# Keys and values of the second and third attention computed inside the sweeps of the attention ahead of them

**Profile.** How to read it: one execution, slowest core, us unless ns; L and a number is a source line. 1 busy time by engine, 2 the same in 40 slices (tenths; PEclk the granted TensorE clock), 3 DMA queues, 4 the chain that set the end, 5 groups by cost and what they waited for, 6 DMA issues and landing times.

```text
span 3156.5 us, 56669 instructions
## 1 busy us (share of the span) xinstructions
PE 3041.5 (96%) x18432; PEld 1131.8 (36%) x18432; DVE 438.2 (14%) x1290; ACT 2547.7 (81%) x2960; POOL 196.5 (6%) x715
## 2 busy tenths in 40 slices
PE   6799999999989989999999999899899999999999
PEld 3432222322233532322332323666522222322256
DVE  3600000100012420000110001644300000100012
ACT  3489999999963269999999998332299999999963
POOL 2000000000000000000000000200000000000000
PEclk9989999999989989999999999999999999999999
DMA  6811111111140011111111113110011111111110
GB/s 190 235 34 37 37 37 36 37 38 37 37 110 0 1 33 37 38 37 37 60 43 38 38 37 93 38 56 1 1 35 37 37 37 43 57 38 37 37 39 7
DMA packets 147561, 146.31 MB, mean 46 GB/s; under 512 B 17512, under 2 KB 100956, under 8 KB 147436
## 3 DMA queue, kind: packets, MB, share of 16 engines
q1 hardware_dynamic: 141552, 142.57, 14.6%
q10 hardware_dynamic: 5884, 2.08, 0.3%
HBM read 115.21 MB, written 29.57 MB: 46 GB/s over the span
## 4 chain that ended last, share of the span: by engine, by line
PE 92%; DVE 4%; issue 1%; SPq 1%; POOL 1%; ACT 1%; DMA 1%; ACTq 0%; DVEq 0%; POOLq 0%
PE PS L2124 39%; PE PS L2143 32%; PE PS L740 5%; PE PS L725 5%; PE PS L727 2%; PE PS L1036 2%; PE PS L1022 1%; SPq L1511 1%; PE PS L1961 0%; PE PS L1023 0%; PE PS L1071 0%; PE PS L1971 0%; PE PS L2038 0%; PE PS L2104 0%; PE PS L2110 0%
## 5 line engine op out<-in xcount | busy, mean ns | idle before, releaser
L1897 ACT ACTIVATE probs<-PS 128x1024 f32<-128x1024 f32 x2496 | 2276.3, 1417 | 26.0 <-PE PS L2143 22.3
L2124 PE MATMUL PS<-probs,vr 128*32 128x512 f32 (+1 forms) x9984 | 1328.3, 604 | 1.9 <-DVE accs L2363 1.9
L2143 PE MATMUL PS<-qs,kr 35*128 35x512 f32 (+2 forms) x4992 | 1109.0, 492 | 6.6 <-ACT probs L1897 3.5
L2143 PEld LDWEIGHTS PS<-qs,kr 35*128 35x128 f32 x4992 | 459.9, 184 | 1278.0 <-ACT probs L1897 1101.1
L763 ACT ACTIVATE probs<-PS 128x512 f32<-128x512 f32 x192 | 114.5, 597 | 272.4 <-PE PS L725 144.3
L1731 POOL COPY vr<-vs 128x72 f32 (+1 forms) x624 | 157.7, 253 | 2793.0 <-PE PS L2124 2453.4
L2124 PEld LDWEIGHTS PS<-probs,vr 128*32 128x32 f32 x9984 | 197.4, 108 | 321.7 <-issue 213.9
L2363 DVE COPY accs<-PS 128x512 f32<-128x512 f32 x12 | 8.3, 692 | 1301.2 <-PE PS L2110 1301.2
L740 PEld LDWEIGHTS PS<-wide,probs 128*128 128x128 f32 x1280 | 151.5, 194 | 17.5 <-issue 16.7
L740 PE MATMUL PS<-wide,probs 128*128 128x128 f32 x1280 | 153.8, 277 | 0.5 <-DVE kf L798 0.5
L2361 DVE TENSOR_TENSOR PS<-PS,stair 128x256 f32<-128x256 f32 x64 | 25.3, 430 | 659.5 <-PE PS L2143 659.5
(11 more groups left out here) (299 smaller groups left out, 1152.5 us busy)
## 6 DMA issues: line engine op xcount, KB each, us to landing
kr<-key_pieces SPq DMA_DIRECT2D x1248, 64.0 KB
key_pieces<-kparts SPq DMA_DIRECT2D x36, 288.0 KB, 4.5
kr<-mask_strips SPq DMA_DIRECT2D x624, 4.0 KB
key_pieces<-probs SPq DMA_DIRECT2D x32, 288.0 KB, 4.8
vs<-values SPq DMA_DIRECT2D x2, 3672.0 KB, 16.9
values<-v_next SPq DMA_DIRECT2D x9, 432.0 KB, 5.5
values<-probs SPq DMA_DIRECT2D x8, 432.0 KB, 5.2
accs<-in_ctx SPq DMA_DIRECT2D x12, 192.0 KB, 4.3
```

Source lines behind the costliest of these rows:

```text
L1897: sc.activation(prob[n % RING][:, :, q0:], PS[:, bank:bank + 2, q0:], ACT.Exp, scale=SCALE).then_inc(p_ready, 1)
L2124: last = te.matmul(PS[32 * j:32 * j + 32, 7, q0:], vr[s.buf(c)][:, at_v:at_v + 32], prob[(n + j // 2) % RING][:, j % 2, q0:], start=fresh, ...
L2143: last = te.matmul(o, kr[b][own, p, :], qs[own, T8 // 2 * s.hh + p, 512 * s.qh + q0:512 * s.qh + 512], start=True, stop=True)
```

**Starting point.**

| what | value |
|---|---|
| device time, median of 3 | 3157.87 us |
| device time of the profiled execution | 3158.26 us |
| its span in the profile | 3156.5 us |
| TensorE matmul busy, whole span | 3041.5 us (96%) |
| ScalarE busy | 2547.7 us (81%) |
| VectorE busy | 438.2 us (14%) |
| exponentials (L1897) | 2496, busy 2276.3 us |
| 80 to 120 us, first stage: TensorE, VectorE, ScalarE busy | 31.86, 20.60, 16.63 us of 40 |
| the same stretch: DMA share, moved | 0.90, 246 GB/s |
| 160 to 200 us, the attention begins: granted clock | 0.74 of full speed |
| 240 to 300 us, in a sweep: TensorE, ScalarE busy | 60.00, 60.00 us of 60 |
| the same stretch: DMA share, moved | 0.11, 37 GB/s |

**Reference program.**

```
for a in (L0, L1, L3):
    K = ctx @ Wk[a] + bk[a]          # 6404 x 128
    V = ctx @ Wv[a] + bv[a]          # 6404 x 128
    x = x + tanh(g_xattn) * (softmax(q K' / sqrt(8)) V) @ Wo[a]
    x = x + tanh(g_ffn) * feed_forward(norm(x))
```

**Modification.** The first stage keeps the keys and values of the first attention alone. The turned tile is stored to memory (`turned_context`) by a queue that GpSimd starts. In three of the four sweeps of the first attention, the second attention's keys, values and key norms are computed from the stored tiles, and in those of the second attention the third's: 51 items (17 tiles, each with an item "keys", "values" and "norms") spread over 45 rounds, one or two to a round, each put in behind a chunk on TensorE, through bank 6. VectorE does what ScalarE did for them before. TensorE's and SyncE's loops over the rounds are unrolled in these sweeps. The diff, cut to its core:

```diff
+LATER_SWEEPS = (0, 1, 3)
+LATER_ITEMS = [(kind, j) for j in range(NTILE) for kind in ("keys", "values", "norms")]
+LATER_ROUNDS = len(LATER_SWEEPS) * (ROUNDS_S - 1)
...
+def later_items(w, i):
+
+    if w % NSW not in LATER_SWEEPS or w >= 2 * NSW:
+        return []
+    k = LATER_SWEEPS.index(w % NSW) * (ROUNDS_S - 1) + i - 1
+    n = len(LATER_ITEMS)
+    return [(w // NSW + 1, q) for q in range(k * n // LATER_ROUNDS, (k + 1) * n // LATER_ROUNDS)]
...
+        ct_later = [c_T0[:, :], c_in0[:, :, :].rearrange("p c d -> p (c d)")[:, 0:TW]]
+        v_later = [kf[:, TC * H * VC * i:TC * H * VC * (i + 1)].rearrange("p (c h v) -> p c h v", c=TC, h=H) for i in range(2)]
...
+        def later_place(a, q):
+
+            kind, j = LATER_ITEMS[q]
+            return kind, j, len(LATER_ITEMS) * (a - 1) + q, USES[j % 2] * (a - 1) + j // 2
+
+        def later_pe(pe, a, q):
+
+            te = nc.tensor
+            kind, j, n, use = later_place(a, q)
+            if n:
+                pe.wait_ge(v_ev, NTILE + n)
+            if kind == "keys":
+                pe.wait_ge(c_loaded[j % 2], 16 * (PREP_LOADS[j % 2] + use + 1))
+                last = te.matmul(PS[:, 6, 0:TW], wk[:, a, :], ct_later[j % 2], start=True, stop=True)
+            elif kind == "values":
+                for c in range(TC):
+                    last = te.matmul(PS[:, 6, c * P:c * P + P], ct_later[j % 2][:, c * P:c * P + P], wv5[:, a, :], start=True, stop=True)
+            else:
+                pe.wait_ge(rows_ready, NTILE * (a - 1) + j + 2)
+                last = te.matmul(PS[32 * a:32 * a + 32, 6, 0:TW], head_of[:, :], ksq[:, 0, :], start=True, stop=True)
+            last.then_inc(gram_mm, 1)
+
+        def later_dve(dve, chain, a, q):
+
+            v = nc.vector
+            kind, j, n, use = later_place(a, q)
+            dve.wait_ge(gram_mm, NTILE + n + 1)
+            if kind == "keys":
+                if use:
+                    dve.wait_ge(later_k_out[j % 2], STORES * use)
+                high, low = kparts[:, 0, :, j % 2, :], kparts[:, 1, :, j % 2, :]
+                keys = PS[:, 6, 0:TW].rearrange("p (c k) -> p c k", c=TC)
+                chain(v.tensor_scalar(high, keys, bqk[:, 1, a:a + 1], None, ALU.add))
+                v.scalar_tensor_tensor(low, keys, bqk[:, 1, a:a + 1], high, ALU.add, ALU.subtract).then_inc(v_ev, 1)
+                v.tensor_tensor(ksq[:, 0, :].rearrange("p (c k) -> p c k", c=TC), high, high, ALU.mult).then_inc(rows_ready, 1)
+            elif kind == "values":
+                if use:
+                    dve.wait_ge(later_v_out[j % 2], 16 * use)
+                v.tensor_tensor(v_later[j % 2][:, :, :, 0:HD], PS[:, 6, 0:TW].rearrange("p (c h d) -> p c h d", c=TC, h=H),
+                                b5[:, a, :].rearrange("p (h d) -> p h d", h=H).unsqueeze(1).to_broadcast([P, TC, H, HD]), ALU.add).then_inc(v_ev, 1)
+            else:
+                v.reduce_max(kmax[32 * a:32 * a + 32, j:j + 1], PS[32 * a:32 * a + 32, 6, 0:TW], X_AXIS).then_inc(v_ev, 1)
+
+        def later_load(sp, j):
+
+            sp.dma_start(ct_later[j % 2], ct_scr[j]).then_inc(c_loaded[j % 2], 16)
+
+        def later_sp(sp, a, q):
+
+            kind, j, n, use = later_place(a, q)
+            if kind != "norms":
+                sp.wait_ge(v_ev, NTILE + n + 1)
+            if kind == "keys":
+                for c in range(PARTS):
+                    for e in range(2):
+                        sp.dma_start(key_scr[TC * j:TC * j + TC, a, e, c].rearrange("c d t k -> (d t) c k"),
+                                     kparts[HALF * e:HALF * e + HALF, c, :, j % 2, :].bitcast(F32)).then_inc(later_k_out[j % 2], 16)
+            if kind == "values":
+                sp.dma_start(v_scr[:, TC * j:TC * j + TC, a - 1, :], v_later[j % 2].rearrange("p c h v -> p c (h v)")).then_inc(later_v_out[j % 2], 16)
+                if j + 2 < NTILE:
+                    later_load(sp, j + 2)
...
                 for c, done in enumerate((k_act, k_low)):
-                    sp.wait_ge(done, at(j, off, 3, 3))
+                    sp.wait_ge(done, at(j, off, 1, 1))
                     for e in range(2):
-                        sp.dma_start(key_scr[bass.ds(at(j, off, TC, 0), TC), :, e, c].rearrange("c a d t k -> (d t) (c a) k"),
-                                     kparts2[b][HALF * e:HALF * e + HALF, c].bitcast(F32).rearrange("p c a k -> p (c a) k")).then_inc(k_out[b], 16)
+                        sp.dma_start(key_scr[bass.ds(at(j, off, TC, 0), TC), 0, e, c].rearrange("c d t k -> (d t) c k"),
+                                     kparts2[b][HALF * e:HALF * e + HALF, c, :, 0, :].bitcast(F32)).then_inc(k_out[b], 16)
                     if ahead and c == 0:
                         sp.wait_ge(gram_mm, at(j, off, 1, 1))
                         load_ctx(j, off + UNROLL, ahead)
-                sp.wait_ge(v_ev, at(j, off, TC, TC))
-                sp.dma_start(v_scr[:, bass.ds(at(j, off, TC, 0), TC), :, :].rearrange("p c m v -> p (c m v)"),
-                             v_next2[b].rearrange("p c m h v -> p (c m h v)")).then_inc(v_out[b], 16)
...
+                def later_stores(s, c):
+
+                    rounds = range(ROUNDS_S - 2, ROUNDS_S) if c is None else [c // TC - 2] if c % TC == TC - 1 and 3 <= c // TC < ROUNDS_S else []
+                    for i in rounds:
+                        for n, q in later_items(s.w, i):
+                            later_sp(sp, n, q)
...
+            def k_step(j, off):
+
+                pool.wait_ge(ct_ready, at(j, off, 1, 1))
+                g.dma_start(ct_scr[bass.ds(at(j, off, 1, 0), 1), :, :].rearrange("o p k -> p (o k)"), c_T[off % 2]).then_inc(ct_out[off % 2], 16)
...
-                for a in range(3):
-                    act.wait_ge(k_ps, at(j, off, 3, a + 1))
-                    if a == 0 and not first:
-                        act.wait_ge(kn_ps, at(j, off, 1, 0))
-                    keys = PS[:, 1 + a, 0:TW].rearrange("p (c k) -> p c k", c=TC)
-                    sc.activation(kparts2[b][:, 0, :, a, :], keys, ACT.Identity, bias=bqk[:, 1, a:a + 1])
-                    sc.activation(ksq[:, a, :], PS[:, 1 + a, 0:TW], ACT.Square, bias=bqk[:, 1, a:a + 1]).then_inc(k_act, 1)
-                    if a == 0 and not last:
-                        rows(j, off + 1, first)
+                act.wait_ge(k_ps, at(j, off, 1, 1))
+                if not first:
+                    act.wait_ge(kn_ps, at(j, off, 1, 0))
+                keys = PS[:, 1 + b, 0:TW]
+                sc.activation(kparts2[b][:, 0, :, 0, :], keys.rearrange("p (c k) -> p c k", c=TC), ACT.Identity, bias=bqk[:, 1, 0:1])
+                sc.activation(ksq[:, 0, :], keys, ACT.Square, bias=bqk[:, 1, 0:1]).then_inc(k_act, 1)
+                if not last:
+                    rows(j, off + 1, first)
 
             def rows(j, off, first=False):
 
                 act.wait_ge(ct_ps, at(j, off, 1, 1))
                 if not first:
-                    act.wait_ge(v_ps, at(j, off, TC, -TC))
+                    act.wait_ge(v_ps, at(j, off, 1, -1))
+                    buffer_out(act, ct_out, 16, j, off)
...
             def k_step(j, off, first=False, last=False, before_last=False):
                 b = off % 2
                 pe.wait_ge(ct_ready, at(j, off, 1, 1))
-                for a in range(3):
-                    if not first:
-                        pe.wait_ge(k_low, at(j, off, 3, a - 2))
-                    te.matmul(PS[:, 1 + a, 0:TW], wk[:, a, :], c_T[b], start=True, stop=True).then_inc(k_ps, 1)
+                if not first:
+                    pe.wait_ge(k_low, at(j, off, 1, 0))
+                te.matmul(PS[:, 1 + b, 0:TW], wk[:, 0, :], c_T[b], start=True, stop=True).then_inc(k_ps, 1)
                 if not last:
                     rows(j, off + 1, before_last)
                 if first:
                     pe.wait_ge(wv_in, 16 * 3)
                 else:
                     norms(j, off - 1)
+                if not first:
+                    pe.wait_ge(v_ev, at(j, off, 1, 0))
                 for c in range(TC):
-                    if not (first and c < 2):
-                        pe.wait_ge(v_ev, at(j, off, TC, c - 1))
-                    te.matmul(PS[:, 4 + (off + c) % 2, 0:3 * D], c_T[b][:, c * P:(c + 1) * P], wv5[:, 0:3, :].rearrange("p a d -> p (a d)"),
-                              start=True, stop=True).then_inc(v_ps, 1)
+                    ins = te.matmul(PS[:, 4 + b, c * D:c * D + D], c_T[b][:, c * P:(c + 1) * P], wv5[:, 0, :], start=True, stop=True)
+                ins.then_inc(v_ps, 1)
...
-                    if s.w % NSW == 2:
+                    if s.w % NSW == 2 or a < 2:
                         for i in range(1, ROUNDS_S):
+                            items = later_items(s.w, i)
                             for c in range(TC):
                                 for g in range(2):
                                     scores(i * TC + c, g)
                                     values(s, i * TC + c - 1, g)
```

(80 more changed lines are left out.)

36 lines of the change are left out of this document (20 added, 16 removed).

**Effect.** Change in run time: -0.94%.

The changed kernel takes 3124.15 us, the median of 4 runs (3120.54 to 3128.37), beside 3154.58 us for the kernel before, the median of its 4 runs (3148.89 to 3158.18). The ratio is 0.9906, with a 95% interval of 0.9887 to 0.9925: faster by 30 us.

What follows compares the result with a forecast made beforehand. It took no engine to fill the first stage's 7.30 us tile, with DMA nearly full, and ScalarE's exponentials to pace the sweeps. 3157.87 - 45 + 4 gave about 3117 us, 8 in 10 within 3102 to 3138.

Steps and rivals of the forecast that it cites:

- The first stage: Ahead of the first attention: 3.0 us less per tile over 15 steady steps, 45 us, all on the path.
- The new tile: First stage: 4.3 us per tile, with TensorE about 3.4 us and the queue's four small key stores and load 4 us.
- The saving of 3.0 us a tile: First stage: a tile falls from 7.30 to 4.3 us, counted over 15 steady steps.
- The feared store of the turned context: First stage: named as less certain; issued by GpSimd, it must land before its buffer is reused two tiles later; no size.
- ScalarE as the limit of the sweeps: Sweeps: exponentials set 1.83 us per half chunk; TensorE, needing 1.66, has 0.17 us to spare, 1.0 per round of six.
- the 4 us allowed for the items: Sweeps: single items of 0.2 to 0.9 us should be absorbed, rounds with two nearly so; 4 us allowed.
- the one idle of ScalarE, 1.5 us: Sweeps of the kernel before: over 70 us with five foreign insertions ScalarE idled once, taken as evidence for absorption.
- The rival: Sweeps: items delay every exponential behind them, all 61 us, giving 3174 us; no own chance, slower overall 0.04.

Runs made afterwards that it cites:

- in thirds: The changed kernel with the keys' product and the values' products put in as single 128-column parts behind separate half chunks: 3129.62 us, ratio 0.9914 to the kernel before.
- in halves: The changed kernel with keys as two 192-column products, values as two products and one, pieces spread evenly: 3110.71 us, ratio 0.9863 to the kernel before.
- less stored: The kernel before, computing everything in the first stage but storing one attention's keys, without the later stores and loads of values: 3144.05 us, one run.
- the first stage alone: The changed kernel without items in the sweeps or the two loads of values; later attentions read the first one's keys: 3098.01 us, ratio 0.9818.

**Why the prediction was right in its total and wrong in one term.**

It forecast 3117 us (3102 to 3138) where 3124 us were measured, faster as expected, by 30 us instead of 41.

**The main cause.** The first stage, which runs alone ahead of the first attention, needs 4.18 us for a context tile in its steady part instead of 7.30, and the first exponential starts at 117.85 us instead of 165.31. These 47.5 us are all of the gain; 17.4 us are given back in the sweeps. With the work in the sweeps left out, the kernel took 3098 us, and sweeps 1, 3, 5 and 7 had their old lengths to 0.02 us. Of the 60 us that this run lay under the kernel before, 49.8 are the first stage's. Another 5.4 lie in sweep 0, which ran at a higher granted clock, and 5.0 in a stretch with a load of values that was left out too.

**The first stage was right, 45 us expected and 47.5 measured.** The prediction said that no engine filled the tile's 7.3 us and named both the work for three attentions and DMA engines that were nearly full. The runs show that both limits stood at nearly the same height. With all the computing kept and two of the three attentions' stores left out, the DMA share fell from 0.90 to 0.40 and the tile still took 7.29 us: products on TensorE, squares and copies on ScalarE and low parts on VectorE wait for each other in turn. With the computing cut and the bytes kept, ScalarE waited 29.9 of 40 us for stores to land and the tile took 7.4 us. The change gained because it cut both. The new tile was put at 4.3 us, from some 4 us of SyncE's queue for four small key stores and one load. The trace agrees: between 46 and 69 us the queue issues these without a wait, and a tile takes 4.18 us. The saving of 3.0 us a tile held for thirteen tiles and not for fifteen, 39.1 us. Another 8.4 came ahead of these tiles and behind them, which the sum didn't have, so that the total lies closer than its term. The feared store of the turned context, issued by GpSimd, set no pace: between 40 and 90 us no engine waited for it.

**ScalarE as the limit of the sweeps was right.** TensorE shows busy 60.00 us of 60 there, and yet took in some 67 us of new work (34 tiles, each with a product of keys that holds it 0.85 us, products of values 0.87 and norms 0.26) for 17.4 us. The prediction had put that work at 61 us. Half a chunk, four pairs of heads being done two at a time, takes 1.83 us, at ScalarE's pace, and behind an insertion 1.66, which is TensorE's own. The Trainium skill ("Trainium Kernel Development and Optimization", section "Performance Expectations") warns that matmul busy time is a bad metric for how close a kernel is to its roofline, since matmuls are pipelined; this trace agrees, by those 1.66 of 1.83 us.

**The step that failed is the 4 us allowed for the items; they cost 17.4.** The prediction compared averages, 1.0 us to spare per round against 0.7 us put in, and said that single items up to 0.9 us would be absorbed. The average held (0.74 us were put in), the single item didn't. When TensorE turns to foreign work, ScalarE has only the scores at hand. With single products put in, which nothing read and no other engine had work with, 256, 384 and 512 columns held TensorE 0.63, 0.85 and 1.06 us and cost 0.09, 0.29 and 0.51 us each, so some 0.55 us of each is free. Some 0.41 us of that is hidden by the scores at hand; the exponential behind 384 columns came 0.44 us late, and 0.15 of this was won back before the next insertion. That TensorE catches up within the round doesn't give back the rest. The items "keys" and "values" hold TensorE 0.85 and 0.87 us, and each of the sweeps 1, 3, 5 and 7, with eleven of them, grew by 3.4 to 3.6 us, some 0.32 an item. As a bare product of the same length costs 0.29, little is left for what VectorE and the queue do for an item.

The evidence for the 4 us was read too kindly. Of the five insertions between 550 and 620 us in the kernel before, four hold TensorE 0.58 to 0.59 us and cost nothing, which is just at that bound. The fifth holds it 2.14 us, and behind it came the one idle of ScalarE, 1.5 us, that the prediction set aside:

```profile
596.05 1.12 PE L443 MATMUL PS<-bo,ones_row 1*128 1x512 f32 x2
597.10 1.16 PE L447 MATMUL PS<-wo,xT 128*128 128x128 f32 x8
598.19 0.73 PE L2143 MATMUL PS<-qs,kr 35*128 35x512 f32 x4
...
598.81 23.97 ACT L1897 ACTIVATE probs<-PS 128x1024 f32<-128x1024 f32 x26 [1.49 <-PE PS L2143]
```

With the same work in pieces of 0.26 to 0.64 us, evenly spread, the four sweeps fell back to within 0.6 us of their old lengths and the kernel took 3110.7 us. Cutting finer doesn't help by itself: in thirds, which hold TensorE 0.42 us each, 1.26 an item, neighbouring half chunks went at 2.08 us and the kernel took 3129.6 us.

**The rival**, that every item delays the exponentials in full (3174 us), falls by the same runs: about a quarter of the work's length came back as time, and in halves nearly none.

**What to carry to other kernels.**

Work moved under a bottleneck on another engine has two prices, to be checked one by one: its sum against what the host engine can spare, and each single portion against what the bottleneck engine has in its buffers. Here some 0.55 us at a time were free, of which the scores at hand hid 0.41, and TensorE caught up by 0.17 us per half chunk. And where no computing engine fills a stage's period, look for two limits of the same height before expecting anything of removing one: here less to store alone, and less to compute alone, each left the tile at 7.3 to 7.4 us, and both together brought it to 4.18.

**What the runs showed of the hardware that was not expected.**

Three products of 128 columns in float32 hold TensorE 0.87 us when put in together and 0.42 us each when put in alone; by the insertions of 128, 384 and 512 columns, an insertion costs about 0.2 us and some 0.21 us per 128 columns.

The granted clock, whose levels are 1.2 and 2.4 GHz, is below full as the first attention begins, by differing amounts. Over the 46 us from the first exponential it was 0.78 in the profiled execution of the kernel before and 0.79 in that of the changed one, and 0.93 in those with less stored, with the first stage alone, and with the computing cut and the bytes kept. Sweep 0, from the first exponential to its copy, took 195.1 us in the kernel before, 189.3 with less stored, 189.7 with the first stage alone and 189.2 with the computing cut. Kernels repeated without a change scatter by as much and more (3148.7 to 3158.8 us for the kernel before), with a mean granted clock of 0.984 in a run of 3148.73 us and 0.98 in one of 3157.44 us, so these 5.4 to 5.9 us can't be put down to the edits. They can't be ruled out as a cause either: the three kernels at 0.93 are those in which the later attentions read the first one's keys, and the other five had 0.78 to 0.82. What decides it wasn't found.
